# Two GNN blocks: the whole program in one block, the last stage begun without barriers, and first-stage rows spread by TensorE

### Which function is being tuned?

```
x = x + GAT(layernorm(x))          # 3125 nodes, 50000 edges + self loops, 4 heads of 64, softmax per target
x = x + MoE(layernorm(x))          # gelu(xW1+b1) (1024 wide), gate, one of 8 experts per row (1024 -> 256)
x = x + GCN(layernorm(x))          # degree-scaled sum over edges, @W + b, relu, row norm
x = x + experts(layernorm(x))      # 8 experts, three 256x256 products each (two with batch norm and relu),
                                   # all 8 mixed by a softmax gate, plus bias bo
```

### What does the change do?

All stages stand in one block, and the light form of every engine runs on from stage two into the last stage without a barrier; only the heavy form meets at counted semaphores (`meet`). The heavy branches are still passed, now all after the last stage. In place of the barrier SP waits for the last product of stage two before it loads the last stage's weights, and POOL and SP wait until all of stage two's scatters have landed. The last stage's buffers lie in the room of `Wd`; its semaphores are reused ones, which SP clears during stage one. In the last stage the gate, softmax and bias of the first tile are placed among the first expert products. In the first part the attention vectors and the bias come as one row each and are spread over the partitions by a product with ones, instead of by 128-fold DMA; the rows of `table0` are stored by SP (even tiles) and POOL (odd tiles), and the loads of fWg and bgrow come earlier in POOL's order.

```diff
+        def rows_out(eng, t, written):
+            eng.wait_ge(xh_copied, t + 1)
+            eng.dma_start(table0[t * PT:(t + 1) * PT, :], XH[:, t, 0:TW]).then_inc(written, 16)
+        def table0_written(eng):
+            eng.wait_ge(t0_written, 16 * ((NT + 1) // 2))
+            eng.wait_ge(t0_odd_written, 16 * (NT // 2))
...
         def pool0(pool):
...
-            pool.dma_start(fWg[:, :, :], f0_Wg.rearrange("(k p) n -> p k n", p=128)).then_inc(weights_in, 16)
-            pool.dma_start(bgrow[:, :], f0_bg.partition_broadcast(128)).then_inc(weights_in, 16)
+            for t in range(1, NT, 2):
+                rows_out(pool, t, t0_odd_written)
             pool.wait_ge(gm_ready, 1)
...
         def sync0(sp):
...
-            for t in range(NT):
-                sp.wait_ge(xh_copied, t + 1)
-                sp.dma_start(table0_tiles[t, :, :], XH[:, t, 0:TW]).then_inc(t0_written, 16)
+            for t in range(0, NT, 2):
+                rows_out(sp, t, t0_written)
...
         def scalar0(act):
+            for i, vec in enumerate((g0_as, g0_ad)):
+                act.dma_start(att[:, i, :], vec.rearrange("(a h) c -> a (h c)", a=1)).then_inc(heads_in, 16)
+            act.dma_start(bias_row, g0_b.rearrange("(a c) -> a c", a=1)).then_inc(heads_in, 16)
...
-            for i, vec in enumerate((g0_as, g0_ad)):
-                act.dma_start(att[:, i, :], vec.rearrange("h c -> (h c)").partition_broadcast(128))\
-                    .then_inc(w0_in, 16)
-            act.dma_start(biasx[:, 0:C], g0_b.partition_broadcast(PT)).then_inc(w0_in, 16)
...
+                if n == WARM // 2:
+                    pe.wait_ge(heads_in, 48)
+                    pe.matmul(ps[7][:, :], ones_w[0:1, :], att.rearrange("p a c -> p (a c)"), start=True, stop=True)
+                    pe.matmul(ps[4][0:PT, 0:C], ones_w[0:1, 0:PT], bias_row, start=True, stop=True).then_inc(heads_up, 1)
...
+        def all_sent(eng):
+            for b in range(3):
+                eng.wait_ge(sent[b], 32 * len(range(b, NSLOT, 3)))
...
+            AMONG = dict(gate=1, soft=4, wrow=6, bias=8)
+            opening = [(what, groups[0][0]) for what in ALONE if what not in AMONG]
+            for what, at in AMONG.items():
+                due.setdefault((0, at), []).append((what, groups[0][0]))
...
+            def sync_last(sp):
+                sp.wait_ge(ex["y_done"], NSLOT)
+                sp.dma_start(W1g[:, :, :], g1_W.rearrange("(k p) n -> p k n", p=128)).then_inc(pf3["weights"], 16)
...
+                all_sent(sp)
+                for t in range(4):
+                    sp.dma_start(x2t[t][:, :], x2v[t, :, :]).then_inc(x2_in[t], 16)
...
+            def gpsimd_last(pool):
+                all_sent(pool)
+                for t in range(NT):
...
+        block = outer.enter_context(nc.Block(no_gpsimd_drain=True))
...
-        with ExitStack() as c1, nc.Block(no_gpsimd_drain=True) as block:
+        with ExitStack() as c1:
...
-        with ExitStack() as c2, nc.Block(no_gpsimd_drain=True) as block:
+        with ExitStack() as c2:
...
-        with ExitStack() as c3, nc.Block(no_gpsimd_drain=True) as block:
```

More of the change, by code:

```diff
@@ L2 @@
 from contextlib import ExitStack
+from itertools import islice
 import concourse.bass as bass
@@ L66, in __call__ @@
         ap = ap[:, 0:n]
+        if len(shape) == 3:
+            return ap.rearrange("p (a b c) -> p a b c", b=shape[1], c=shape[2])
         return ap if len(shape) == 1 else ap.rearrange("p (a b) -> p a b", b=shape[1])
@@ L213, in two_block_gnn @@
         w0_in = early("w0_in")
+        heads_in = early("heads_in")
+        heads_up = early("heads_up")
+        bias_up = early("bias_up")
+        t0_odd_written = sem("t0_odd_written")
         x_in = [sem(f"x_in{i}") for i in range(len(XCHUNKS))]
@@ L288, in two_block_gnn @@
         W0 = second_part(128, [KC, WA])
-        att = second_part(128, [2, C])
+        att = second_part(1, [2, C])
+        bias_row = second_part(1, [C])
         wtmp = second_part(128, [C])
@@ L311, in pool0 @@
             pool.dma_start(dst_pad[0:E], dst).then_inc(padded, 16)
-            pool.wait_ge(narrow_ready, 1)
-            pool.dma_start(dst16[0:E].rearrange("(p j) -> p j", p=PT), dst_u16).then_inc(padded, 16)
             chain = Chain(pool, p_chain)
@@ L325, in pool0 @@
             chain(pool.memset(bdparts[:, :, :], 0.0))
+            pool.wait_ge(narrow_ready, 1)
+            pool.dma_start(dst16[0:E].rearrange("(p j) -> p j", p=PT), dst_u16).then_inc(padded, 16)
             pool.dma_start(fW1[:, :, :], f0_W1.rearrange("(k p) n -> p k n", p=128)).then_inc(weights_in, 16)
+            pool.dma_start(fWg[:, :, :], f0_Wg.rearrange("(k p) n -> p k n", p=128)).then_inc(weights_in, 16)
+            pool.dma_start(bgrow[:, :], f0_bg.partition_broadcast(128)).then_inc(weights_in, 16)
             pool.wait_ge(parts_out, 32)
@@ L350, in sync0 @@
                 x_chunk(sp, i)
-            table0_tiles = table0.rearrange("(t p) n -> t p n", p=PT)
-            for t in range(NT):
-                sp.wait_ge(xh_copied, t + 1)
-                sp.dma_start(table0_tiles[t, :, :], XH[:, t, 0:TW]).then_inc(t0_written, 16)
+            for t in range(0, NT, 2):
+                rows_out(sp, t, t0_written)
         def weights0_in(sp):
@@ L373, in scalar0 @@
             act.activation(tried, ones_w[0:PT, 0:1], ACT.Sqrt)
+            act.wait_ge(heads_up, 1)
+            act.activation(biasx[:, 0:C], ps[4][0:PT, 0:C], ACT.Copy).then_inc(bias_up, 1)
             chunk_of = {t0: i for i, (t0, t1) in enumerate(XCHUNKS)}
@@ L473, in heads @@
             def heads():
-                v.wait_ge(w0_in, 64)
+                v.wait_ge(w0_in, 16)
+                v.wait_ge(heads_up, 1)
                 for a in range(2):
                     for k in range(KC):
-                        chain(v.tensor_tensor(wtmp, W0[:, k, 0:C], att[:, a, :], ALU.mult))
+                        chain(v.tensor_tensor(wtmp, W0[:, k, 0:C], ps[7][:, a * C:(a + 1) * C], ALU.mult))
                         chain(v.tensor_reduce(W0[:, k, C + a * HEADS:C + (a + 1) * HEADS],
@@ L573, in vector0 @@
                 v.wait_ge(xh_done, j + 1)
+                if j == 0:
+                    v.wait_ge(bias_up, 1)
                 v.tensor_tensor(XH[:, j, :], ps[2 + j % 2][0:PT, 0:WA], biasx, ALU.add).then_inc(xh_copied, 1)
@@ L684, in sync_far @@
             with if_far_apart(sp):
+                table0_written(sp)
                 load_windows(sp, pm["taken_src"], pm["taken_dst"], pm["win_src"], pm["win_dst"],
@@ L791, in two_block_gnn, with meet @@
         rs_got = sem("ex_rs_got", 3)
+        gnn_got = [sem(f"gnn_got{b}", NCH) for b in range(2)]
+        met = sem("met")
+        def meet(eng, n):
+            eng.drain()
+            eng.sem_inc(met, 1)
+            eng.wait_ge(met, 5 * n)
         hist = ps[2]
@@ L804, in two_block_gnn @@
+        sync_last, gpsimd_last, scalar_last, tensor_last, vector_last = last_stage()
+        outer = ExitStack()
+        block = outer.enter_context(nc.Block(no_gpsimd_drain=True))
+        with ExitStack() as c1:
             s1 = allocator(c1)
@@ L901, in _ @@
                     sp.wait_ge(pf1["g_clear"], 1)
-                    sp.wait_ge(t0_written, 16 * NT)
+                    table0_written(sp)
                     sp.wait_ge(xh_free, 1)
@@ L914, in _ @@
                             targets(sp, d + 2, at)
+                        if d == 5:
+                            for s in to_clear:
+                                sp.sem_clear(s)
                         if d == 2:
@@ L950, in _ @@
                     sp.wait_ge(pf1["dst_in"], 16 * NT)
-                    for b in range(3):
-                        sp.wait_ge(sent[b], 32 * len(range(b, NSLOT, 3)))
+                    sync_last(sp)
             @block.gpsimd
@@ L992, in _ @@
                 with if_light(pool):
-                    pool.wait_ge(t0_written, 16 * NT)
+                    table0_written(pool)
                     for d in range(NT):
@@ L1011, in _ @@
                             scatter(NT - 1)
+                    gpsimd_last(pool)
             @block.scalar
@@ L1136, in _ @@
                             act.activation(rsq[:, :], degs[:, :], ACT.Sqrt).then_inc(ex["root_ready"], 1)
+                    scalar_last(act)
             @block.tensor
@@ L1335, in _ @@
                                 .then_inc(pf1["cnt_done"], 1)
+                    tensor_last(pe)
             @block.vector
@@ L1616, in _ @@
                             v.reciprocal(deg_in[:, :], rsq[:, :])
+                    vector_last(v)
         def if_heavy(eng):
@@ L1621, in if_heavy @@
             return eng.If(total > NT)
-        p1 = {n: pf1[n] if n in pf1 else middle("gat_" + n) for n in (
+        free = iter(ex.values())
+        p1 = {n: pf1[n] if n in pf1 else next(free) for n in (
             "win_src", "win_dst", "win_row", "taken_src", "taken_dst", "idx_ready", "masks_ready", "adm_ready",
@@ L1669, in _ @@
```

(46 more changed lines are left out.)

696 lines of the change are left out of this document (357 added, 339 removed).

### What does the profiler show before the change?

One profiled execution on the slowest core, in us unless ns is written; L12 is line 12 of the kernel. 1 busy time (PEld: TensorE's weight loads), 2 busy tenths in 40 slices (PEclk: granted clock), 3 DMA queues, 4 the chain that ended last, 5 costly groups with the idle time before them and its releaser, 6 DMA issues. The chain is left out here.

```text
span 1621.3 us, 21883 instructions
## 1 busy us (share of the span) xinstructions
PE 1380.8 (85%) x7244; PEld 1110.7 (69%) x7245; DVE 784.7 (48%) x2158; ACT 675.0 (42%) x1352; POOL 1003.7 (62%) x1007
## 2 busy tenths in 40 slices
PE   5548888888888888788892499999999999999997
PEld 4336666666666765677771388878888878888886
DVE  5636655665567655445554134453443443344221
ACT  3324443444444444342331155554434443444342
POOL 1477777777777777135564777677776676667100
PEclk7868889888988898899996599999999999999999
DMA  4477876665555554347751333233332332233100
GB/s 136 127 205 237 225 233 209 200 169 151 160 168 163 150 163 141 97 136 239 238 174 44 107 108 101 87 103 107 110 101 79 104 98 88 82 104 97 39 7 8
DMA packets 111300, 214.63 MB, mean 132 GB/s; under 512 B 34701, under 2 KB 71386, under 8 KB 111141
## 3 DMA queue, kind: packets, MB, share of 16 engines
q0 software_dynamic: 57216, 137.98, 29.6%
q1 hardware_dynamic: 52561, 73.85, 14.7%
q10 hardware_dynamic: 1396, 1.23, 0.3%
HBM read 177.97 MB, written 37.36 MB: 133 GB/s over the span
## 5 line engine op out<-in xcount | busy, mean ns | idle before, releaser
L2417 POOL DMA_INDIRECT G<-table,src_all x425 | 447.6, 1053 | 192.9 <-issue 142.0
L962 POOL DMA_INDIRECT G<-table,src_all x425 | 404.8, 952 | 138.7 <-issue 127.9
L1168 PE MATMUL bank<-G,L 128*125 128x261 f32 x900 | 213.8, 388 | 18.8 <-DVE G L1368 18.8
L2450 ACT ACTIVATE h<-bank,bns 128x250 f32<-128x250 f32 (+1 forms) x240 | 112.6, 520 | 231.0 <-PE bank L2541 231.0
L1168 PEld LDWEIGHTS bank<-G,L 128*125 128x125 f32 x900 | 166.1, 189 | 51.9 <-DVE G L1368 19.8
L2541 PE MATMUL bank<-xF,L 128*128 128x250 f32 (+1 forms) x960 | 194.2, 346 | 1.0 <-ACT h L2450 1.0
L2563 PE MATMUL bank<-L,h 128*125 128x256 f32 x800 | 193.3, 381 | 0.0
L2552 PE MATMUL bank<-h,L 128*128 128x250 f32 (+1 forms) x960 | 192.3, 343 | 0.0
L2541 PEld LDWEIGHTS bank<-xF,L 128*128 128x128 f32 x960 | 163.7, 194 | 20.2 <-issue 3.7
L2552 PEld LDWEIGHTS bank<-h,L 128*128 128x128 f32 x960 | 160.2, 192 | 14.9 <-issue 1.7
L2659 DVE SCALAR_TENSOR_TENSOR ot<-bank,wgt,ot 125x256 f32<-125x256 f32 x200 | 89.2, 479 | 166.4 <-PE bank L2563 166.2
(11 more groups left out here) (324 smaller groups left out, 1781.5 us busy)
## 6 DMA issues: line engine op xcount, KB each, us to landing
G<-sorted_rows SPq DMA_DIRECT2D x32, 642.0 KB
G<-table,src_all POOLq DMA_INDIRECT x850, 2.8
L<-dst SPq DMA_DIRECT2D x24, 531.2 KB
Wd<-in_L_ffn_Wd_dram SPq DMA_DIRECT2D x8, 1024.0 KB, 18.8
sorted_rows<-L SPq DMA_DIRECT2D x9, 642.0 KB, 13.6
L<-in_L_ffn_W_dram SPq DMA_DIRECT2D x16, 256.0 KB
table<-Wd SPq DMA_DIRECT2D x25, 127.0 KB
G<-table SPq DMA_DIRECT2D x25, 127.0 KB
```

Of the source, the lines that this page charges most:

```text
L962: pool.indirect_dma_start(Gs[b][:, j, 0:TW], None, table0, bass.IndirectOffsetOnAxis(src_all[:, d, j:j + 1], 0))\
L1168: m = pe.matmul(acc[0:PT, 0:TW + 1], OHs[b][0:rows_of, j, PW:MW], Gs[b][0:rows_of, j, 0:TW + 1], start=(j == 0), stop=(j == ALL - 1))
L2417: pool.indirect_dma_start(rows_of(t, j), None, table1, bass.IndirectOffsetOnAxis(src_all[:, t, j:j + 1], 0))\
L2450: m = act.activation(h1[q % 2][:, k, 0:n], bank1[:, k * 2 * PT:k * 2 * PT + n], ACT.Relu, bias=bns[:, 1, e, k:k + 1], scale=bns[:, 0, e, k ...
```

### How fast was the old version?

| what | value |
|---|---|
| time, median of 3 (lowest, highest) | 1617.76 us (1616.07, 1619.61) |
| the profiled execution: time, span | 1623.2 us, 1621.3 us |
| PE busy | 1380.8 us (85%) |
| POOL busy | 1003.7 us (62%) |
| DVE busy, ACT busy | 784.7 us (48%), 675.0 us (42%) |
| POOL, 425 gathers of stage one | 404.8 us busy, 952 ns each |
| POOL, 425 gathers of the last stage | 447.6 us busy, 1053 ns each |

### What was predicted before the run?

POOL's gathers were taken to bound stage one and the last stage's opening, PE stage two and the pairs. The terms 7 + 13 + 1 + 3 = 24 us gave 1594 us from 1617.8, 8 times in 10 between 1584 and 1606.

### Faster or slower?

Faster: a run takes 0.66% less time than it did.

The changed kernel takes 1606.23 us (median of 13 runs, 1600.16 to 1617.07) against 1617.76 us before (13 runs, 1615.45 to 1623.59): a ratio of 0.9934, 95% interval 0.9917 to 0.9952, so 11.5 us or 0.7% faster. The forecast was 1594 us in a range that ended at 1606.

What follows compares the result with a forecast made beforehand.

Steps and rivals of the forecast that it cites:

- 7 us for the first part: Start of stage one: without the wait for the table's stores, gathers start at about 70 instead of 77.2 us: 7 us less.
- The joint, 13 us: Between stage two and last stage: waiting for scatters alone, gathering starts at about 870 instead of 882.9 us: 13 us less.
- 1 us for the masks: Opening of the last stage: masks DVE built in the first microseconds of gathering are made earlier, perhaps 1 us more gained.
- 3 us for the gate among the products: Last stage's opening: moving tile 0's gate to bias removes 4.5 us before the first product; a part counts, 3 us.
- The tail, 0 give or take 2 us: Program end: one barrier fewer, but three heavy branches behind the last store instead of one: 0, give or take 2 us.
- The strongest way to slower: POOL's twelve stores, from 56 us, cost nearly 2 us each; joint's gain lost to tail, slow PE: 1623 us (slower: 0.03).

### Why was the prediction right in its direction and wrong in its size?

The main cause of the gain is the joint between stage two and the last stage. With the joint alone changed the kernel had the same ratio to the kernel before (0.9934, interval 0.9918 to 0.9950) as with everything changed, and in the changed kernel's trace POOL goes from its last scatter of stage two to its first gather of the last stage in 3.8 us instead of 16.3. What went away there is the way past two heavy forms (5.6 us) and three barriers with the clearing of semaphores (7 to 8 us), 12.5 us in all.

1. **The step that failed: 7 us for the first part.** The prediction said that POOL's gathers pace stage one, that they would start at 70 instead of 77.2 us once the wait for the table's stores was gone, and that all behind would shift with them. Each of the three links broke, and the term came to nothing: with the first part changed alone the kernel took 1618.1 us, a ratio of 0.9993 (0.9982 to 1.0004).
   - The starting point was misread. The last rows are copied at 65.5 us, not at 61, and the wait of 9.6 us was the longest of three traces with the old first part; in the other two it was 4.4 and 5.7 us.
   - The wait for the stores was removed, but another took its place. POOL, which now issues twelve of the stores, starts the reduction of the graph check 6.2 us after its input is ready, and the gather starts 2.9 us after the check is done. It started at 74.4 us, and with the old first part beside the new joint at 74.3 us. Why POOL came late to the reduction stays open.
   - The start of the gathers does not set the end of stage one. The last scatter of stage one is at 723.1 against 722.7 us. DVE waits for the second tile's rows until 122.5 us (122.6 before), a copy stands behind that wait, and PE waits 4.0 us for the copy. With the copy moved ahead of the wait, the gathers started at the same time (74.2 us), PE started 4.8 us earlier, the last scatter came 7.2 us earlier and the kernel took 1602.9 us, 0.9903 (0.9887 to 0.9918), against 0.9934 (0.9917 to 0.9952). The error was to take an engine that is at work all the time for the one that sets the pace.

2. **The joint, 13 us and 1 us for the masks: right in the trace.** The first gather of the last stage came 12.9 us earlier (882.9 to 870.0), the first tile's seventeenth 15.2 us (905.3 to 890.1), as DVE built its first masks before the gathers began: 2.3 us for the masks instead of 1. The reason given was only half of it. The prediction spoke of two skipped blocks and three barriers in one breath, and did not name the clearing of semaphores between them. A single barrier put back into the changed kernel, without a drain of POOL, left the gap at 2.9 us and the time at 1604.6 us; the kernel before with all its barriers but empty heavy blocks had a gap of 10.7 us. So of the old 16.3 us about 3 are the scatter and its landing, 5.6 the way past the heavy code, and the other 8 three barriers with the clearing, of which the clearing is the likelier part but was not tried alone.
   The Trainium skill, page "Runtime: NRT & Kernel Launch", section "Instruction fetch mechanics", says that a taken branch whose target lies outside the instruction memory's window "forces a DMA fetch of the target page before execution can continue". The traces agree: without that code the changed kernel's tail fell by 6.9 us and the old gap by 5.6 us, and the packets of the instruction queues in them fell from 12 to none and from 13 to 2. How much of it is the fetch, and how much the branch and the load of the value that it tests, no run here shows.

3. **3 us for the gate among the products: about right, some 2 us.** With gate, softmax and bias of the first tile put back ahead of the first expert product the kernel took 1610.8 us, 2.6 us more by the ratios, and 2.1 us more by the trace; the intervals overlap, so the size rests on the traces.

4. **The tail, 0 give or take 2 us: 1.7 us worse.** The prediction let the lost barrier and the two added branches cancel. The result is inside its range for this term, at the bad end: 11.2 us instead of 9.5 from DVE's last piece to the end. The branches that the joint lost were moved there: without heavy code the tail is 4.3 us and the kernel takes 1600.5 us. Three heavy branches cost 6.9 us behind DVE's last piece, one cost 4.3 us before.

5. **What stays open: some 4 to 6 us between trace and clock.** The two traces differ by 17.8 us, the medians by 11.5. The profiled executions of the three kernels that had several blocks lay 5.4, 4.6 and 3.0 us above the medians of the same kernels; those of the seven kernels with one block between 5.9 below and 1.9 above, at a mean of 0.9 below. All three lie near the top of their kernels' own executions, so this may be chance, or the old joint may be longer while it is profiled than in a plain run; in either case a sum read from the trace is too large. That was not tested apart. It is why the missing 12.5 us (24 forecast, 11.5 measured) are made up of 7 from the first part, about 2 in the tail, and a rest of 4 or so that no single row shows.

The strongest way to slower was that POOL's late stores would delay the gathers. They cost 0.5 us each to issue, not 2, and the stores were no longer waited for; what came late on POOL was the graph check, by 3.2 us.

### What carries over to other kernels?

Before counting a wait that a change removes, look at it in more than one trace, and follow the first tiles behind it: an earlier start of one engine reaches the end only if each wait after it, and above all a once-only piece placed behind a wait for data, comes earlier as well. At a joint, price the parts apart: here one barrier cost nothing that shows, a drain of POOL behind its indirect DMAs 7 us more, and each branch past a heavy form that is never run 2 to 4 us (6.9 us for three, 5.6 us for two, 4.3 us for one). A fixed piece that is moved from the middle to the tail is still paid, and the tail has nothing to hide it.

### What did the runs show of the hardware that was not expected?

- A drain of POOL behind its last scatter held the barrier until 9.1 us after POOL's last busy instruction (10.1 us after its start), and a barrier without that drain let POOL go 2.9 us after the start of the scatter.
- Two DVE operations of 2.4 us (the first masks) ran together with POOL's indirect DMA instructions, which then took 2.0 to 2.7 us instead of 1.0 (866.20 with 1.98 us, against 0.98 us of the last scatter before). In the kernel before the same masks fell on POOL's second and third gather, which took 2.1 and 2.0 us. A piece that is moved to overlap can slow its new neighbour.
- The heavy code is never executed with these inputs, and yet its presence cost 6.9 us in the changed kernel's tail: 1600.5 against 1606.2 us in the medians, 0.9891 against 0.9934 in the ratios. In that tail 12 packets of instructions were fetched, and none without the heavy code.
